# ScalarE instead of GpSimd for the permutation matrices and the deflation blocks of a batched divide-and-conquer eigensolver

**Profile.** How to read it: one execution, slowest core, us unless ns; L and a number is a source line. 1 busy time by engine, 2 the same in 40 slices (tenths; PEclk the granted TensorE clock), 3 DMA queues, 4 the chain that set the end, 5 groups by cost and what they waited for, 6 DMA issues and landing times.

```text
span 6618.7 us, 60317 instructions
## 1 busy us (share of the span) xinstructions
PE 2494.6 (38%) x16082; PEld 1631.6 (25%) x16082; DVE 5105.1 (77%) x19726; ACT 1400.2 (21%) x4744; POOL 417.4 (6%) x89
## 2 busy tenths in 40 slices
PE   1544444444372644719061163010583000100576
PEld 0121122222241323315051153010473000100454
DVE  4666666666799999999869977999798999999300
ACT  0000000001223324142220021133231121122255
POOL 0000000000000000000112031010330100100000
PEclk9666665555576675858585586555796555555788
DMA  5000000000000000000120003100002000200110
GB/s 114 13 16 26 15 15 17 18 19 23 25 13 7 7 7 8 13 7 0 20 53 0 0 7 72 25 0 0 7 14 97 0 0 1 87 0 0 38 51 13
DMA packets 142053, 140.46 MB, mean 21 GB/s; under 512 B 28445, under 2 KB 128426, under 8 KB 134826
## 3 DMA queue, kind: packets, MB, share of 16 engines
q1 hardware_dynamic: 141738, 136.97, 7.6%
HBM read 110.43 MB, written 26.41 MB: 21 GB/s over the span
## 4 chain that ended last, share of the span: by engine, by line
DVE 66%; PE 19%; DMA 5%; issue 5%; ACT 3%; SPq 1%; DVEq 0%; POOL 0%; ACTq 0%; PEldq 0%
PE psum L1829 7%; DVE big_b L1028 4%; DVE gvec L363 2%; DVE big_b L1032 2%; DMA big_b<-rows_dram 2%; PE psum L1849 1%; DVE big_b L1026 1%; DVE big_b L647 1%; DVE big_b L650 1%; DVE big_a L1038 1%; DVE vt L487 1%; DVE big_a L1036 1%; DVE big_b L1031 1%; DVE big_a L361 1%; DVE big_b L1082 1%
## 5 line engine op out<-in xcount | busy, mean ns | idle before, releaser
L1829 PE MATMUL psum<-big_a 128*32 128x508 f32 (+59 forms) x4032 | 445.6, 613 | 39.4 <-ACT big_a L1792 39.4
L1990 PE MATMUL psum<-plane,big_b 128*128 128x128 f32 x192 | 36.9, 373 | 871.5 <-DVEq L1163 854.8
L1282 DVE RECIPROCAL f_ln<-f_ln 128x16 f32<-128x16 f32 x20 | 5.1, 253 | 430.6 <-ACT f_ln L1391 429.1
L1482 PE MATMUL psum<-plane,big_a 128*128 128x128 f32 x192 | 50.1, 429 | 650.5 <-ACT big_a L1398 627.8
L1980 PE MATMUL psum<-big_b 128*128 128x128 f32 x384 | 64.0, 344 | 606.3 <-ACT big_b L1913 606.3
L1990 PEld LDWEIGHTS psum<-plane,big_b 128*128 128x128 f32 x192 | 33.0, 197 | 873.7 <-issue 855.5
L1976 PE MATMUL psum<-vt,big_b 128*128 128x128 f32 (+1 forms) x384 | 70.3, 368 | 469.5 <-POOLq L1193 469.5
L1533 PE MATMUL psum<-big_b 128*128 128x512 f32 x544 | 243.7, 610 | 0.0
L1028 DVE RECIPROCAL big_b<-big_b 128x512 f32<-128x512 f32 x70 | 234.7, 3353 | 2.4
L356 DVE TENSOR_TENSOR dot_parts<-psum,plane 128x8 f32<-128x8 f32 (+6 forms) x109 | 20.8, 191 | 274.3 <-PE psum L1829 274.3
L1652 POOL TENSOR_TENSOR big_a<-big_a,plane 128x2048 f32<-128x2048 f32 x28 | 185.5, 6625 | 731.7 <-ACT big_a L1616 601.9
(11 more groups left out here) (682 smaller groups left out, 10416.5 us busy)
## 6 DMA issues: line engine op xcount, KB each, us to landing
big_a<-rows_dram SPq DMA_DIRECT2D x4, 4096.0 KB, 12.2
vt<-pairs_dram SPq DMA_DIRECT2D x504, 32.0 KB
big_a<-rows_dram SPq DMA_DIRECT2D x4, 2048.0 KB, 17.2
big_a<-rows_dram SPq DMA_DIRECT2D x2, 3072.0 KB, 19.8
big_b<-rows_dram SPq DMA_DIRECT2D x2, 3072.0 KB, 26.7
big_b<-adj SPq DMA_DIRECT2D x2, 2048.0 KB, 17.6
big_b<-adjT SPq DMA_DIRECT2D x2, 2048.0 KB, 39.3
lap_dram<-big_b SPq DMA_DIRECT2D x4, 1024.0 KB, 11.2
```

What stands on the lines that cost most here:

```text
L1482: ins = t.transpose(psum[0:parts, bank, g * N:(g + 1) * N], src(g), ident)
L1829: ins = t.matmul(psum[i * SPAN:i * SPAN + MW, 0, 0:4 * wide], v_masked[:, i, q * MW:(q + 1) * MW], anode[:, g:g + 4, k + 1:N + 2 * u], sta ...
```

**Timings so far.**

- median of 3 runs: 6610.08 us (6607.97 to 6614.09)
- the profiled execution: 6620.51 us, its span 6618.7 us
- busy in the span: DVE 5105.1 us (77%), PE 2494.6 (38%), ACT 1400.2 (21%), POOL 417.4 (6%)
- instructions: DVE 19726, PE 16082, ACT 4744, POOL 89
- merges without the row stage, in four stretches: 2021 us: levels of 32 and 64, and the two turns of the level of 128

**Task.**

```python
deg = jnp.sum(A, axis=-1)
d_isqrt = jax.lax.rsqrt(deg)
Lap = deg[..., :, None] * jnp.eye(n) - A
Lap_norm = d_isqrt[..., :, None] * Lap * d_isqrt[..., None, :]
_, U = jnp.linalg.eigh(Lap_norm)                      # 64 matrices of 128 x 128
agg = jnp.einsum('bmn,bmd->bnd', U, features)
h = jax.nn.relu(jnp.einsum('bnd,hd->bnh', agg, W0) + b0)
ret = jnp.einsum('bnm,bmo->bno', U, jnp.einsum('bnh,oh->bno', h, W1) + b1)
```

**Change tried.** The function `p_level` is removed and with it all of POOL's work in the merges; `p_turn` stays. A new function `a_weights` builds the same two matrices on ACT, one call per batch:

- it waits for `perm_free`, copies the 16 ranks, and writes (rank - iota) squared with 16 instructions of 128 columns, one per graph, with the rank as bias; then one instruction over 2048 elements takes relu(1 - x), which is 1 where the square is 0 and 0 elsewhere. It signals `perm_ready`, now without waiting for the deflation;
- it waits for `deflate_ready` if the batch is the first of its solve, and writes `deflate` with one copy per block column (4, 2 or 1 instructions of 512, 1024 or 2048 elements), scaled by a 0/1 column of the mask. It signals `spread_ready`, for which PE waits ahead of line 1980, and `deflate_spread` at the end of a solve.

The call for batch 0 stands at the head of a turn, the call for batch u+1 right behind ACT's copy of batch u to `vt` and so ahead of the passes 2u and 2u+1. Several semaphores of the clearing instructions are joined into one, with the same order of work.

```diff
-        def p_level(p, lp, lev):
...
-            p.wait_ge(S("to_node_read"), lev + 1)
-            with p.Fori(0, nsolve) as i:
-                p.wait_ge(S("deflate_ready"), i + (SOLVES[lev] + 1))
-                for u in range(subs):
-                    p.wait_ge(S("perm_free"), i * subs + (NBATCH * lev + u + 1))
-                    rank = col["rank"][:, bass.ds(i * gs_ + u * GB, GB)]
-                    lp(p.tensor_copy(rank_c[:, :], rank))
-                    lp(p.tensor_tensor(perm, over(pl["iota"], GB, 1), over(rank_c[:, :], N, 2), ALU.subtract))
-                    lp(p.tensor_scalar(perm, perm, 0.0, None, ALU.is_equal))
...
-                    lp(p.tensor_tensor(wide, over(mine, nb, 2), over(inside, GB, 1), ALU.mult))
-                    p.sem_inc(S("perm_ready"), 1)
-                lp.rewind()
-                p.sem_inc(S("deflate_spread"), 1)
+        def a_weights(a, lp, lev, i, u):
+
+            blk, gs_ = LEVELS[lev], GS[lev]
+            nb, subs, width = N // blk, gs_ // GB, gs_ * PAIR[lev]
+            a.wait_ge(S("perm_free"), i * (subs * PAIR[lev]) + (NBATCH * lev + u + 1))
+            lp(a.copy(rank_c[:, :], col["rank"][:, bass.ds(i * width + u * GB, GB)]))
+            for g in range(GB):
+                apart_n = lp.go(a.activation(perm[:, g, :], pl["iota"], ACT.Square, bias=rank_c[:, g:g + 1], scale=-1.0))
+            lp.after(apart_n)
+            a.activation(perm_w, perm_w, ACT.Relu, bias=pl[f"block{N}"][:, 0:1], scale=-1.0).then_inc(S("perm_ready"), 1)
+            if u % subs == 0:
+                a.wait_ge(S("deflate_ready"), i * PAIR[lev] + (u // subs + SOLVES[lev] + 1))
...
+            for b in range(nb):
+                spread = lp.go(a.activation(wide[:, :, b, :], mine, ACT.Copy, scale=pl[f"block{blk}"][:, b * blk:b * blk + 1]))
+            lp.after(spread)
+            a.sem_inc(S("spread_ready"), 1)
+            if u % subs == subs - 1:
+                a.sem_inc(S("deflate_spread"), 1)
...
+                a.wait_ge(S("to_node_read"), lev + 1)
                 with a.Fori(0, NPAIR[lev]) as i:
 
+                    a_weights(a, act_lp, lev, i, 0)
                     for u in range(subs):
...
                         a.activation(vt_at(i * width + u * GB), pall(4).rearrange("p (g n) -> p g n", g=GB), ACT.Copy).then_inc(S("y_copied"), 1)
+                        if u < subs - 1:
+                            a_weights(a, act_lp, lev, i, u + 1)
...
                         t.wait_ge(S("w_copied"), i * subs + done)
+                        t.wait_ge(S("spread_ready"), i * subs + done)
```

More of the change, by code:

```diff
@@ new lines, in a_weights @@
+        def a_weights(a, lp, lev, i, u):
[9 more added lines that the diff above has]
+                a.wait_ge(S("deflate_ready"), i * PAIR[lev] + (u // subs + SOLVES[lev] + 1))
+            mine = row_tiles[:, 0, :].rearrange("p (g n) -> p g n", n=blk)[:, u % subs * GB:(u % subs + 1) * GB, :]
+            wide = deflate_w.rearrange("p (g b n) -> p g b n", g=GB, b=nb)
+            for b in range(nb):
[4 more added lines that the diff above has]
+                a.sem_inc(S("deflate_spread"), 1)
@@ L1273, in v_front_start @@
             v.wait_ge(S("weights_in"), WEIGHT_DMAS * 16)
-            v.wait_ge(S("pads_zero"), 1)
+            v.wait_ge(S("cleared"), 3)
             st(v.tensor_tensor(b_g[:, 0:256], b_g[:, 0:256], b_hh, ALU.add))
@@ L1643, in a_turn, with p_turn @@
                 a.copy(four_flat(q_out, b), psum[:, 4 + b, :]).then_inc(S("turn_ready"), 1)
-        def p_turn(p, lp, q):
+        def p_turn(p, q):
             p.wait_ge(S("gram_ready"), 4 * q + 4)
@@ L1784, in a_tridiagonal @@
             a.wait_ge(S("tri_started"), 1)
-            a.wait_ge(S("masks_zero"), 2)
+            a.wait_ge(S("cleared"), 2)
             for b0, size in PANELS:
@@ L1899, in _ @@
             base += SWEEPS * 2
+            act_lp = Steps(a, S("scalar_loop_step"))
             wide = lambda t: t.rearrange("p g n -> p (g n)")
@@ L1936, in _ @@
                     root(i * (ROOT_ITERS + 1) + (base + 1 + ROOT_ITERS), ms[:, 15, 0:width])
+                    act_lp.rewind()
                     for u in range(subs):
@@ L2005, in _ @@
         def _(p):
-            p.memset(big_a[:, 0:B * AW + AW], 0.0).then_inc(S("masks_zero"), 1)
-            p.wait_ge(S("masks_zero"), 1)
+            p.memset(big_a[:, 0:B * AW + AW], 0.0).then_inc(S("cleared"), 1)
+            p.wait_ge(S("cleared"), 1)
             p.wait_ge(S("lap_ready"), 1)
-            p.memset(v_masked[:, :, :], 0.0).then_inc(S("masks_zero"), 1)
+            p.memset(v_masked[:, :, :], 0.0).then_inc(S("cleared"), 1)
             p.wait_ge(tri_ready, 1)
-            p.memset(f_hp, 0.0).then_inc(S("pads_zero"), 1)
-            p.memset(vt[:, 0:32, :], 0.0).then_inc(vt_cleared, 1)
+            p.memset(f_hp, 0.0).then_inc(S("cleared"), 1)
+            p.memset(vt[:, 0:32, :], 0.0).then_inc(S("cleared"), 1)
             p.wait_ge(leaves_ready, 1)
-            p.memset(vt[:, 32:, :], 0.0).then_inc(vt_cleared, 1)
-            pool_lp = Steps(p, S("pool_loop_step"))
+            p.memset(vt[:, 32:, :], 0.0).then_inc(S("cleared"), 1)
             p.sem_inc(S("deflate_spread"), 1)
@@ L2018, in _ @@
                 for q in TURNS[lev]:
-                    p_turn(p, pool_lp, q)
-                p_level(p, pool_lp, lev)
+                    p_turn(p, q)
         @block.sync
@@ L2112, in _ @@
             sy.wait_ge(leaves_stored, 64)
-            sy.wait_ge(vt_cleared, 2)
+            sy.wait_ge(S("cleared"), 5)
             for b in range(NL):
```

8 lines of the change are left out of this document (1 added, 7 removed).

**After the run.** Faster: a run takes 1.3% less time than it did.

The changed kernel takes 6521.27 us (median of 4 runs, 6518.32 to 6539.08), the kernel before on the same chip 6611.31 us (4 runs, 6607.97 to 6614.09). The ratio is 0.987, with a 95% interval of 0.9851 to 0.9888: about 90 us less. The profiled execution took 6520.77 us with a span of 6519.0; before, the span was 6618.7. The prediction said 6521.9.

What follows compares the result with a forecast made beforehand. The prediction took DVE to bound the merges, its instructions lengthened by POOL. Gain 92.2 us less 4.0 us of new waits gave -88.2: median 6610.1 becomes 6521.9 us, range 6505 to 6548.

Steps and rivals of the forecast that it cites:

- The cost hidden in DVE's instructions: In the merges, DVE instructions beside POOL's twelve batches run long, booked as work; removing the batches gives 92.2 us.
- 12.5 + 15.1: Level of 32: gain of 12.5 us beside the second batch, 15.1 us beside the third and fourth.
- one opening of 8.04: Start of a turn, lines 998 to 1005: 14.25 us beside a batch, 6.21 without, so 8.04 us gained.
- 8.8: Level of 128, second batch of each turn: lines 1036 to 1039 get 8.8 us shorter.
- 8.0 + 14.9: Level of 64: gain of 8.0 us beside the second batch, 14.9 us beside the third and fourth.
- ACT's call: One `a_weights` call in the level of 64 takes ACT 9.2 us, 4.78 of it for sixteen squares.
- The two new waits: Level of 64, batches 2 and 3: DVE waits on ACT's `apart` 2.0 us, twice, 4.0 us in all.
- What was said to cost nothing: Batches 0 and 1, level of 32's batches 2 and 3, PE's `spread_ready` wait and SP's reload: all hidden, nothing lost.
- the first: Rival, 6 in 100: ACT loads the square root's table in each merge pass, 46 us, so 6568 us.
- The second: Rival, 4 in 100: any engine writing the matrices holds DVE; net -6 us, 6604 us, no change.
- The third, fetching: Rival, 3 in 100: ACT's longer program stalls its jumps into pass loops, 3.0 us at 36 roots, 108 us: 6630.

Runs made afterwards that it cites:

- run 1: Changed kernel plus, for each batch, 12 POOL instructions of 512 columns that read constant tiles and whose results nobody uses; 6566.9 us, ratio 0.993.
- run 2: Changed kernel plus, for each batch, 26 POOL memsets of 512 columns behind one small product; 6525.6 us, ratio 0.987.
- run 3: Changed kernel with ACT building both matrices twice in each call; 6543.65 us, ratio 0.9896.
- runs 5 and 6: Changed kernel with half the work back on POOL: first the permutation matrix, 6569.52 us; then instead the spreading that writes `deflate`, 6560.21 us.
- run 4: Changed kernel with the calls for batches 2 and 3 of the level of 64 moved between `apart` and the slope sums; 6517.07 us, ratio 0.9853.

**Why the prediction was right.**

The time, 6521.27 against 6521.9, and its steps one by one:

- *The cost hidden in DVE's instructions.* Right, and shown from four sides: put back with unused reads (run 1), absent with writes (run 2), absent with twice the work on ACT (run 3), split in two parts that add up (runs 5 and 6). The sum was 92.2 us; DVE's busy time in the merges fell by 92.2.
- *By place.* The merges of 32: 12.5 + 15.1 and one opening of 8.04 are 35.6; DVE's busy time fell by 35.6 and the stretch by 35.9. Those of 128: 8.8 and 8.04 are 16.8 per turn; DVE's busy time fell by 16.8 in each and the stretches by 17.3 and 16.8. Those of 64: 8.0 + 14.9 are 22.9, and DVE's busy time fell by 22.9. Less 4.0 for the new waits the prediction had 18.9; 16.5 came, and the 2.4 between are the waits of the next but one point.
- *ACT's call.* 9.2 us were worked out from rows, 9.37 measured. A square takes 4.78 us for sixteen, to the hundredth what line 1927 took in the earlier trace rows. By the Trainium skill, "ScalarE: Activation LUTs", section "Rules for kernel authors", I had estimated 11.3 us for the call, with 0.41 us for a square. A single square does take 0.386 us in the trace, but squares behind one another overlap, and sixteen add 0.30 each; so the estimate of the call was too long.
- *The two new waits.* This term was mis-sized: "two waits of 2.0 us", 4.0 in all, measured 6.3 (2.85 and 3.46). From the square root to the end of `apart` the prediction had 9.46 + 9.2 + 7.73; it was 10.1 + 9.4 + 7.7 the first time. Most of the miss is PE's product, which came 6.33 and 6.85 us after the copy instead of 5.68, and not the new work. Its 32 matmuls took 6.15 and 6.67 us at a granted clock of 0.60 and 0.55, where they had taken 5.50 and 5.44 at 0.68 and 0.69 in the kernel before. Why the clock was lower was not tested. The place of the waits and their number, two, were right, and moving the call takes them away (run 4).
- *What was said to cost nothing.* Batches 0 and 1, batches 2 and 3 in the level of 32, PE's wait for `spread_ready`, SP's reload: the list of DVE's waits after the change names none of them.
- *The rivals.* No table was loaded in the merges (the last load ends at 3144.7, ahead of them), so the first fell. The second, that any writer holds DVE, fell with runs 2 and 3. The third, fetching, left nothing: the passes of the level of 32 are 29.55 us as before, and those of a pair without a new wait 45.84.

The agreement to 0.6 us is partly luck. The sum of the mechanism was -88.2 and the stages gave -86.6; the medians differ by 90.0 and the two profiled spans by 99.7. Of the 13.1 us between the stages and the spans 5.1 are the clock in stretches that PE sets, and the other 8.1 have no cause shown. Why the clock's rise came earlier in one trace than in the other was not tested and stays open.

**What to carry to other kernels.**

An engine that is nowhere in the chain of waits can still cost the path. Look for instructions of one form whose duration has two values, and at what else runs while they are long; if it is POOL reading SBUF, move that work to an engine that doesn't hold DVE, as ACT didn't here. Cut POOL's instructions only where nobody waits for POOL and DVE's own are short. When work is moved to an engine with idle time, count from the last thing it must wait for to the next that is asked of it, and put the work where it waits anyway.

**What the runs showed of the hardware.**

- POOL's instruction holds a two-input DVE instruction, and not always to its end. Against the one-input compare (line 1188, 5.4 us) in the kernel before, the hold ended 3.5 us after the compare had begun: line 1002, 2.29 us alone, took 5.62 and 5.64. Why is not shown. Against the two-input ones of 3.6 and 4.5 us it ended at their end. One-input copies and scalar operations of DVE were held to the end of POOL's, the compare's too (the 3.50 and 5.25 us in the earlier trace rows). Reductions and reciprocals were not held: beside POOL's reads reductions of 2048 elements took 2.29 us and reciprocals of 512 took 3.35, as elsewhere.
- The holding works both ways and in turns. POOL's instruction of 4.5 us took 12.82 beside DVE's passes of 8.69, and one of 512 columns about 8 us (four in 32.31).
- 312 memsets of POOL, 168 us, cost DVE 2.6 us (run 2).
- ACT's sixteen squares of 128 columns with a bias from a column end within 4.78 us, and doubling ACT's share of such work left DVE's busy time as it was (5012.4 us in run 3, 5013.2 after).
- 32 equal matmuls of PE took 6.46 us at a granted clock of 0.57 and 3.81 at 1.00, in one stretch of the same trace.
